# The stacked query and key rows of a second attention, in three groups over different row groups instead of eight units

### Which function is being tuned?

```python
def _L1_attn_ref(x, w_Q, w_K, w_V):      # 16 heads of 8 channels, no mask
    q = (x @ w_Q).reshape(Bs, Ts, H, HD).transpose(0, 2, 1, 3)
    k = (x @ w_K).reshape(Bs, Ts, H, HD).transpose(0, 2, 1, 3)
    v = (x @ w_V).reshape(Bs, Ts, H, HD).transpose(0, 2, 1, 3)
    scores = jnp.einsum('bhtd,bhsd->bhts', q, k) / jnp.sqrt(jnp.asarray(HD, x.dtype))
    probs = jax.nn.softmax(scores, axis=-1)
    attn = jnp.einsum('bhts,bhsd->bhtd', probs, v)
    return attn.transpose(0, 2, 1, 3).reshape(Bs, Ts, H * HD)

x = x + _layernorm(_L0_attn_ref(_layernorm(x), ...))    # a: 16 heads of 64, causal, rotary
x = x + _layernorm(_L0_ffn_ref(_layernorm(x), ...))     # b: 8 routed experts (two a row) and a shared one
x = x + _layernorm(_L1_attn_ref(_layernorm(x), ...))    # c
x = x + _layernorm(_L1_ffn_ref(_layernorm(x), ...))     # d: 4 routed experts (two a row)
```

### Which lines change?

The eight units become three groups of three, three and two units. A group first makes the matmuls of the high parts of its units, each in a row group and a PSUM bank of its own, then those of the low parts. ScalarE evicts the first two groups (four units of the queries and two of the keys), VectorE the last (two of the keys). In the order of the work four expert pieces stand behind the first group, three behind the second and none behind the third. The wait for the evicted values of v moves from the third unit to the first group.

```diff
--- before.py
+++ after.py
@@ -41,7 +41,7 @@
 GROUPS = 4
 HQ = H1 // GROUPS
 QUADS = NB * H1 // GROUPS
-STACKS = 2 * HQ
+STACKS = (((0, 0), (1, 0), (2, 0)), ((3, 0), (0, 1), (1, 1)), ((2, 1), (3, 1)))
 
 
 def expert_pieces(n):
@@ -73,10 +73,10 @@
     pieces = expert_pieces(n)
     head, body, tail = pieces[:NF], pieces[NF:-2 * NB], pieces[-2 * NB:]
     order, used = list(head), 0
-    for u in range(STACKS):
+    for u, gap in enumerate((NF, NB - 1, 0)):
         order.append(("stack", u, 0))
-        order.append(body[used])
-        used += 1
+        order += body[used:used + gap]
+        used += gap
     while ("bias", 0, 0) not in body[:used]:
         order.append(body[used])
         used += 1
@@ -578,21 +578,24 @@
 
             def c_stacks(b, u):
 
-                hq, keys = u // 2, u % 2
                 if u == 0:
                     pe.wait_ge(s_sel, 8 + HQ)
                     pe.wait_ge(c_hi, b + 1)
                     pe.wait_ge(c_lo, b + 1)
+                    pe.wait_ge(c_v, b + 1)
+                if u == 1:
+                    pe.wait_ge(c_qst, HQ * b + 3)
                 if u == 2:
-                    pe.wait_ge(c_v, b + 1)
-                if u >= 3 and (u - 3) % 2 == 0:
-                    pe.wait_ge(c_qst, HQ * b + (u - 3) // 2 + 1)
-                if u >= 3 and (u - 3) % 2 == 1:
-                    pe.wait_ge(c_kst, HQ * b + (u - 3) // 2 + 1)
-                rows = slice(32 * hq, 32 * hq + 32)
-                pe.matmul(ps[:, u % 3, :], sel[rows, 2 * keys, :], chi[rows, keys, :], start=True, stop=False)
-                pe.matmul(ps[:, u % 3, :], sel[rows, 2 * keys + 1, :], clo[rows, keys, :], start=False,
-                          stop=True).then_inc(c_stack_ps, 1)
+                    pe.wait_ge(c_qst, HQ * b + HQ)
+                    pe.wait_ge(c_kst, HQ * b + 1)
+                for bank, (hq, keys) in enumerate(STACKS[u]):
+                    rows = slice(32 * hq, 32 * hq + 32)
+                    pe.matmul(ps[:, bank, :], sel[rows, 2 * keys, :], chi[rows, keys, :], start=True, stop=False)
+                for bank, (hq, keys) in enumerate(STACKS[u]):
+                    rows = slice(32 * hq, 32 * hq + 32)
+                    last = pe.matmul(ps[:, bank, :], sel[rows, 2 * keys + 1, :], clo[rows, keys, :], start=False,
+                                     stop=True)
+                last.then_inc(c_stack_ps, 1)
 
             def c_max_scores(k, b, c, v):
                 i, hq = v // HQ, v % HQ
@@ -973,9 +976,11 @@
                     if what == "turn":
                         act.wait_ge(c_mt_ps, c + 1)
                         act.activation(mrow[:], ps[:, SBANK, :], ACT.Copy).then_inc(c_mrow, 1)
-                    elif what == "stack" and e % 2 == 0:
-                        act.wait_ge(c_stack_ps, STACKS * c + e + 1)
-                        act.activation(qst[:, e // 2, :], ps[:, e % 3, :], ACT.Copy).then_inc(c_qst, 1)
+                    elif what == "stack" and e < 2:
+                        act.wait_ge(c_stack_ps, len(STACKS) * c + e + 1)
+                        for bank, (hq, keys) in enumerate(STACKS[e]):
+                            act.activation((kst if keys else qst)[:, hq, :], ps[:, bank, :],
+                                           ACT.Copy).then_inc(c_kst if keys else c_qst, 1)
                     elif what in ("up", "weights"):
                         piece(k, b, what, e, m)
                 c_main(c)
@@ -1137,8 +1142,9 @@
                                   ALU.subtract).then_inc(c_lo, 1)
 
             def c_stack(b, u):
-                dve.wait_ge(c_stack_ps, STACKS * b + u + 1)
-                dve.tensor_copy(kst[:, u // 2, :], ps[:, u % 3, :]).then_inc(c_kst, 1)
+                dve.wait_ge(c_stack_ps, len(STACKS) * b + u + 1)
+                for bank, (hq, keys) in enumerate(STACKS[u]):
+                    dve.tensor_copy(kst[:, hq, :], ps[:, bank, :]).then_inc(c_kst, 1)
 
             def c_max(b, v):
                 i, hq = v // HQ, v % HQ
@@ -1303,7 +1309,7 @@
             def experts_and_attention(k, b, c):
 
                 for what, e, m in interleave(FFN[k]["n"]):
-                    if what == "stack" and e % 2 == 1:
+                    if what == "stack" and e == 2:
                         c_stack(c, e)
                     elif what == "max":
                         c_max(c, e)
```

### Where does the old version spend its time?

How to read it: one execution, slowest core, us unless ns; L and a number is a source line. 1 busy time by engine, 2 the same in 40 slices (tenths; PEclk the granted TensorE clock), 3 DMA queues, 4 the chain that set the end, 5 groups by cost and what they waited for, 6 DMA issues and landing times.

```text
span 2243.4 us, 35532 instructions
## 1 busy us (share of the span) xinstructions
PE 2011.2 (90%) x12224; PEld 1247.6 (56%) x12224; DVE 1395.7 (62%) x3153; ACT 1162.5 (52%) x2150; POOL 340.4 (15%) x441
## 2 busy tenths in 40 slices
PE   3979999989999899989989899998999989998786
PEld 1646766456564565626656366554766456663434
DVE  5854666388473884657746587557766388573633
ACT  2734653648326573366634666355753647436162
POOL 5031010040101401032010311005010040101001
PEclk7989999989899899999989999899999989999688
DMA  5706000052000610007000160002400042000000
GB/s 144 231 24 188 1 6 1 1 149 59 12 1 1 174 34 11 1 11 197 2 11 1 37 171 6 6 1 78 130 7 6 1 133 74 6 1 1 1 5 5
DMA packets 44819, 108.21 MB, mean 48 GB/s; under 512 B 6077, under 2 KB 7114, under 8 KB 44106
## 3 DMA queue, kind: packets, MB, share of 16 engines
q1 hardware_dynamic: 43946, 103.55, 16.2%
q0 software_dynamic: 672, 2.10, 0.3%
HBM read 61.59 MB, written 44.04 MB: 47 GB/s over the span
## 4 chain that ended last, share of the span: by engine, by line
PE 66%; DVE 17%; issue 8%; ACT 4%; POOL 2%; DMA 2%; DVEq 0%; ACTq 0%; POOLq 0%; SPq 0%
PE ps L684 17%; PE ps L676 12%; PE ps L507 6%; PE ps L516 6%; PE ps L492 4%; ACT pt L901 3%; PE ps L647 3%; PE ps L493 3%; DVE nm L1146 3%; PE ps L526 3%; PE ps L607 3%; DVE t L1076 2%; PE ps L631 2%; PE ps L490 1%; DVE pb L1103 1%
## 5 line engine op out<-in xcount | busy, mean ns | idle before, releaser
L911 ACT ACTIVATE hid<-ps,f0b 128x512 f32<-128x512 f32 x288 | 197.0, 687 | 351.3 <-PE ps L676 312.5
L1146 DVE TENSOR_REDUCE nm<-ps 128x4 f32<-128x2048 f32 x128 | 293.2, 2291 | 94.9 <-PE ps L607 94.9
L865 ACT ACTIVATE pb<-ps,nm 128x128 f32<-128x128 f32 (+3 forms) x512 | 268.3, 531 | 124.0 <-DVE nm L1094 123.7
L684 PEld LDWEIGHTS ps<-f0w,hid 128*128 128x128 f32 x2304 | 281.1, 197 | 50.5 <-issue 49.7
L684 PE MATMUL ps<-f0w,hid 128*128 128x128 f32 x2304 | 296.8, 284 | 0.7 <-DVE acc L1252 0.7
L347 POOL TENSOR_SCALAR rstd<-mv 128x2 f32<-128x2 f32 x128 | 28.0, 219 | 1714.6 <-DVE mv L1033 1714.6
L1094 DVE TENSOR_REDUCE nm<-ps 128x1 f32<-128x128 f32 (+3 forms) x512 | 234.0, 485 | 68.9 <-PE ps L493 62.0
L676 PE MATMUL ps<-xta,f0w 128*128 128x512 f32 x504 | 265.9, 648 | 10.8 <-issue 10.6
L901 ACT ACTIVATE pt<-ps 128x1024 f32<-128x1024 f32 x256 | 241.0, 1024 | 35.5 <-PE ps L635 33.0
L492 PE MATMUL ps<-ks,qs 128*128 128x128 f32 (+3 forms) x512 | 202.3, 397 | 0.0
L1252 DVE SCALAR_TENSOR_TENSOR acc<-ps,comb,acc 128x128 f32<-128x128 f32 x416 | 116.8, 343 | 122.4 <-PE ps L684 121.5
(11 more groups left out here) (155 smaller groups left out, 2935.3 us busy)
## 6 DMA issues: line engine op xcount, KB each, us to landing
qs<-rotated SPq DMA_DIRECT2D x128, 256.0 KB, 4.7
rotated<-hi SPq DMA_DIRECT2D x40, 512.0 KB, 6.2
rotated<-lo SPq DMA_DIRECT2D x40, 512.0 KB, 7.0
ks<-rotated SPq DMA_DIRECT2D x64, 256.0 KB, 6.6
f0w<-f0w SPq DMA_DIRECT2D x2, 2304.0 KB
x<-x SPq DMA_DIRECT2D x8, 256.0 KB, 2.7
f1w<-f1w SPq DMA_DIRECT2D x2, 1024.0 KB
out<-x POOLq DMA_DIRECT2D x8, 256.0 KB, 3.0
```

The source lines that it names most:

```text
L684: last = pe.matmul(ps[:, y_bank(k, b, e), m * P:m * P + P], hid[e % 2][:, f, m * P:m * P + P], g["w2"][:, e, f, :], start=(f == 0), stop=( ...
L865: act.activation(pb[:, h % 2, SEG[i]:SEG[i] + n], ps[:, u % 4, 0:n], ACT.Exp, bias=nm[:, u % 8:u % 8 + 1], accum_out=sums[:, h % 2, i:i + ...
L911: act.activation(hid[e % 2][:, m, :], ps[:, 4 + u % RING, :], ACT.Gelu_apprx_tanh if k == "b" else ACT.Gelu, bias=g["b1"][:, e, m:m + 1]). ...
L1146: dve.tensor_reduce(nm1[:, i, :, hq], ps[:, 0:GROUPS, :], AX_X, ALU.max, negate=True).then_inc(c_nm, 1)
```

### How long did it take before?

| | before |
|---|---|
| three runs, median | 2246.77 us |
| lowest and highest | 2235.68 and 2247.55 us |
| profiled execution, its own time | 2245.09 us |
| span of its trace, mean granted clock of TensorE | 2243.4 us, 0.931 |
| PE busy | 2011.2 us (90%) |
| PEld (weight loads) busy | 1247.6 us (56%) |
| DVE busy | 1395.7 us (62%) |
| ACT busy | 1162.5 us (52%) |
| chain that ended last, by engine | PE 66%, DVE 17%, issue 8%, ACT 4% |

### What was expected?

PE was taken to bound the stretch of maxima and experts (71.73 of 74 us busy). Groups saving 24 us and waits for VectorE 9 us sum to 33 us, giving 2214 us, between 2180 and 2236.

### What happened to the run time?

The kernel now needs 2.8% less time.

| | before | after |
|---|---|---|
| median | 2241.81 us | 2177.86 us |
| lowest and highest | 2235.68 and 2247.55 us | 2174.07 and 2184.9 us |
| ratio to before, 95% interval | | 0.9719, [0.9677, 0.976] |
| span of the profiled execution, mean granted clock | 2243.4 us, 0.931 | 2176.1 us, 0.945 |

The kernel became 64 us faster, 2.8%; its two profiled spans differ by 67.3 us. (The 2246.77 us stated ahead of the prediction are the median of three runs; with a fourth the median before is 2241.81 us.) The timeline of the kernel after at its first sequence answers to the earlier trace rows.

A forecast was written before the change was run, and what follows sets the result against it.

The forecast's parts named there:

- Step 1: Start of a second-attention sequence: one unit's two matmuls hold PE 0.66 us; matmuls on different row groups run side by side.
- Step 2: Same place: three groups hold PE about 2.3 us instead of 5.3 us, saving 3.0 us per sequence, 24 us over eight.
- Step 3: Loop passes: PE's 1.52 us idle for VectorE's late evictions goes away, 1.5 us in six passes, 9 us.
- Step 4: Granted clock of 0.76 in the loop's stretch: slow part may shorten, several us per pass, or move later; sets range width only.
- Step 5: ScalarE's three evictions in a row, 1.8 us between Gelus, fit its idle time (4.41 of 16 us busy); nothing allowed.
- the feared way to a slower kernel: Bunched evictions delay Gelus and matmuls 2 us a group, slow clock lasts longer: about 2262 us; chance of slower 0.04.

### Why the direction was right and the gain only half forecast

The forecast took 33 us off 2246.77 us and gave 2214 us, between 2180 and 2236. The kernel took 2177.86 us, 64 us less than the 2241.81 us measured before.

**The main cause.** Three units on different row groups, put side by side, hold TensorE no longer than one unit did: 0.66 us for six matmuls as for two. With the changes between 32-row and 128-row work that fell away, this is 34 us of the 67.3 us between the two profiled spans. The second cause is a slow clock after waits for VectorE, which is gone: 14 us in three stretches, beside 4.7 us of the waits themselves. A run with the groups and their order of the expert pieces, VectorE still evicting all the keys, took 0.9745 [0.9705, 0.9786] of the time before; the whole change takes 0.9719 [0.9677, 0.976]. A run with the new evictions alone, the eight units left in place, took 0.9888 [0.9869, 0.9906]. The two gains, 57.6 and 26.8 us by the medians, do not add up to the 64 us of both, since either of them alone brings the same stretches back to full clock. What the order of the pieces is worth without the groups was not tried.

**Where the 67.3 us between the two profiled spans come from.** The stretch from a sequence's first unit to its first score maxima took 16.3 us where nothing disturbed it and takes 12.0 us now: 4.27 us less in each of the eight, 34 us. In three passes of the loop it had taken 22.5 us; that 18.9 us more, over three times 16.25, is 4.7 us in which TensorE waited for VectorE and 14 us of clock. The maxima behind it (the same work before and after) fell by 9.1 us in all: in five passes they had 0.95 to 0.97 of the full clock, and now have 1.00 in four of these. Of the 9.1 us 5.5 lie behind the three slow stretches and 3.3 behind two that had no wait. The last 5.0 us lie elsewhere in the passes.

**Step 1, the price of a unit on TensorE: right.** The prediction put 0.66 us on a unit and said that matmuls on different row groups run side by side. Both hold. The Trainium skill says so on the page "TensorEngine Tiling (Array Packing)", section "Key Properties": different tiles of the array can load weights and multiply in parallel. The trace agrees, three units in the 0.66 us of one.

**Step 2, the price of the groups: mis-sized.** The prediction gave the groups 2.3 us and the saving 3.0 us per sequence, 24 us in all. It measured 4.27 us and 34 us. Five slots of TensorE fell away, 8 - 3 = 5 times 0.66 us, 3.3 us. The remaining 0.97 us goes with the changes between 32-row and 128-row matmuls, which the prediction did not count. With eight units left in place each expert piece that made hidden rows (line "up") took 1.05 us from its start to the next unit (595.72 to 596.77); four of them in a row, as the groups leave them, take 3.63 us to the next group (333.15 to 336.78), 0.57 us less than four times 1.05. For the three pieces of line "down" it is 0.4 us (3 times 1.08, 602.58 to 603.66, against 2.87 us, 337.45 to 340.32). Five changes to and fro saved, 0.97 us: 0.19 us each. The same section of the Trainium skill's page says that changing the tiling mode drains TensorE. The trace agrees in so far as a change there and back costs 0.19 us; that a drain is what costs it is not shown.

**Step 3, the wait for VectorE: right in kind, counted too often.** The prediction took one wait of 1.52 us from the trace and multiplied it by the six passes of the loop, 9 us. Three passes had it, 1.52, 1.58 and 1.63 us. In the first pass VectorE was not late. In the other two it came back after the same gap and was only just in time: its eviction ended 0.05 and 0.23 us before TensorE's next unit (878.43 against 878.48, 1686.64 against 1686.87). There TensorE had run at 0.54 and 0.52 of the full clock just before its first unit, which fits its coming later than in the three passes with a wait.

**Step 4, the clock: left out of the sum, and this is the step that put the time outside the range.** The prediction saw a granted clock of 0.76 in a pass and let it set only the width of the range. It was worth 14 us in the three stretches, and the maxima behind these three fell by 5.5 us. Without these 19.5 us the kernel would have taken about 2197 us (an estimate, 2177.86 and these 19.5 us), inside the range. What the trace already showed is that the slow stretches were just the three with a wait. Taking the wait away, with every unit left in place, brought the clock to 1.00 in all of the eight stretches and took 26.8 us off the median (33 us off the profiled span), although the waits themselves were only 4.7 us.

**Step 5, ScalarE's three evictions in a row: rightly set at nothing.** They take 1.58 us (333.27) between two Gelus, while TensorE makes four pieces in 3.63 us. The next group started without a wait for them in every sequence, so the feared way to a slower kernel, Gelus and matmuls held back by 2 us a group, did not come about.

**What stays open** is how the wait and the thin use of the array share in the slow clock. Units without a wait kept a clock of 0.99 or 1.00 in their stretch. Waits of 1.5 to 1.6 us between single units were followed by the lower level for about half of a 22.5 us stretch. Waits of 0.8 to 1.0 us and of 1.8 to 2.0 us between groups left the stretch at full clock; the maxima behind had a bit over 3 us at the lower level in three of five and in four of four such passes, but also in two passes with groups and no wait, one of them in the kernel after. So between single units the wait is needed, and that groups suffer less from it fits these runs; a rule can't be read from them.

### What carries over to other kernels?

Matmuls that contract over 32 rows cost nearly nothing beside one another on different row groups (0.66 us for three units) and a full slot each alone (0.66 us for one): gather them, and count the changes between 32-row and 128-row work as well, 0.19 us each here. When a trace shows a stretch at a lower clock, look for a wait in it and price both: here 4.7 us of waits went with 14 us of clock in the same stretches. A wait found in one pass of a loop should be counted in all passes before it is multiplied.

### What was not expected of the hardware?

VectorE stood idle for 3.37, 3.43 and 3.47 us in three passes, between the last instruction of one pass of the loop and the first of the next, with no releaser in the profile; work that others need at once is badly placed there.

The order of the matmuls inside a group made no difference: high and low parts of a unit next to each other took 0.67 us a group, all high parts first 0.66 us. The Trainium skill's page "TensorE: Matmul & The Clock Gate", section "Part 3: Packing small matmuls — row/col tiling", says that matmuls start strictly in the order of the program. The records differ: 591.50 three high parts, 591.84 three low parts, from a program that alternates them. In the order of the program a low part follows its own high part 0.34 us later and can share that time only with the next unit's high part, so a group would take about four times 0.34 us, 1.4 us (an estimate from these rows); it took 0.67 us. What changes the order between the program and these records is not shown.
